# Encoder: state in 32x32 diagonal blocks, and another order of keys, states and values

### What is the reference?

```python
N_LAYER, N_HEAD, D_MODEL, D_FF = (6, 16, 128, 512)
D_HEAD = D_MODEL // N_HEAD          # 8
M_FEAT = 2 * D_MODEL // N_HEAD      # 16
CHUNK = 128

def _favor_phi(x, omega):
    x = x * D_HEAD ** (-0.25)
    u = jnp.einsum('bhsd,dm->bhsm', x, omega)
    nrm = 0.5 * jnp.sum(x * x, axis=-1, keepdims=True)
    phi = jnp.concatenate([jnp.exp(u - nrm), jnp.exp(-u - nrm)], axis=-1)
    return phi * M_FEAT ** (-0.5)

def _causal_linear_attention(Qp, Kp, V):
    ...
    kv = jnp.einsum('bhclm,bhcld->bhcmd', Kc, Vc)
    ksum = Kc.sum(axis=3)
    kv_pre = jnp.cumsum(kv, axis=2) - kv
    ks_pre = jnp.cumsum(ksum, axis=2) - ksum
    scores = jnp.einsum('bhcim,bhcjm->bhcij', Qc, Kc)
    scores = jnp.where(mask, scores, 0.0)
    num = jnp.einsum('bhcij,bhcjd->bhcid', scores, Vc) + jnp.einsum('bhcim,bhcmd->bhcid', Qc, kv_pre)
    den = scores.sum(-1) + jnp.einsum('bhcim,bhcm->bhci', Qc, ks_pre)
    out = num / (den[..., None] + ATT_EPS)

# per layer
q, k, v = proj(Wq[l], bq[l]), proj(Wk[l], bk[l]), proj(Wv[l], bv[l])
a = _causal_linear_attention(_favor_phi(q, omega[l]), _favor_phi(k, omega[l]), v)
h1 = _layer_norm(out + a @ Wo[l] + bo[l], g1[l], be1[l])
y = relu(h1 @ W1[l] + bf1[l]) @ W2[l] + bf2[l]
out = _layer_norm(h1 + y, g2[l], be2[l])
```

### What does the change do?

The prefix state is formed as sixteen 32x32 products instead of four 128x128 products, is masked as 128x128 elements instead of 128x512, and is applied with 32 rows of it against 32 rows of the query features instead of 128 against 128. On TensorE, `states` moves ahead of the first `up`, and `turn_keys` ahead of `turn_hidden`. On ScalarE, `turned_keys` comes first, then `turned_hidden`, then the attention output of the last tile. On VectorE, `normalise(i, 1)` moves behind `attention_sum` and `value`. The rest of the diff makes the mask from `pm`, which has for each of its two columns a one in the rows of that head of the pair.

```diff
@@ -278,7 +278,7 @@
         bks = s.sb("bks", [P, nlayers])
         beb = s.sb("beb", [P, 2, D])
         cm = s.sb("cm", [P, P])
-        bm = s.sb("bm", [P, 4, 2, 2, DH])
+        bm = s.sb("bm", [P, 2, 2, DH])
         mhalf = s.sb("mhalf", [P, TILES])
 
         xT = s.sb("xT", [P, G])
@@ -292,7 +292,7 @@
         vx = s.sb("vx", [P, 2, TILES, NH, 32])
         vc = s.sb("vc", [P, 2, 2, NH // 2, 32])
         kt = s.sb("kt", [P, 2, 2, P])
-        st = s.sb("st", [P, 2, 2, P])
+        st = s.sb("st", [P, 4, 32])
         sm = s.sb("sm", [P, 2, 4, 4, P])
         osb = s.sb("osb", [P, 2, 4, 2, 32])
         oT = s.sb("oT", [P, 8, 32])
@@ -470,8 +470,9 @@
                                             skip_group_check=True)
                     if t % 2:
                         for r in range(4):
-                            ins = pe.matmul(where[r], st[:, t // 2, f, 32 * r:32 * r + 32],
-                                            qf[:, b, f, t * P:(t + 1) * P], start=False, stop=True,
+                            rows_r = slice(32 * r, 32 * r + 32)
+                            ins = pe.matmul(where[r], st[rows_r, t // 2 * 2 + f, :],
+                                            qf[rows_r, b, f, t * P:(t + 1) * P], start=False, stop=True,
                                             skip_group_check=True)
                 ins.then_inc(av_done, 1)
 
@@ -540,8 +541,10 @@
                 pe.wait_ge(kt_ready, it + 1)
                 for j in range(2):
                     for f in range(2):
-                        ins = pe.matmul(b_a[:, (2 * j + f) * P:(2 * j + f + 1) * P], kt[:, j, f, :],
-                                        vc[:, it % 2, j, 4 * f:4 * f + 4, :], start=True, stop=True)
+                        for r in range(4):
+                            ins = pe.matmul(b_a[32 * r:32 * r + 32, (2 * j + f) * 32:(2 * j + f + 1) * 32],
+                                            kt[:, j, f, 32 * r:32 * r + 32], vc[:, it % 2, j, 4 * f + r, :],
+                                            start=True, stop=True)
                 ins.then_inc(st_done, 1)
 
             def out_projection(it):
@@ -586,10 +589,11 @@
             def iteration(i):
                 att, nxt, prev, ffn = valid(i), valid(i + 1), valid(i - 1), valid(i - 2)
 
+                if att:
+                    states(i)
                 if ffn:
                     up(i - 2, 0)
                 if att:
-                    states(i)
                     combine(i, 0)
                 if ffn:
                     up(i - 2, 1)
@@ -632,10 +636,10 @@
                     combine(i, 3)
                 if nxt:
                     scores(i + 1, 0)
+                if nxt:
+                    turn_keys(i + 1)
                 if prev:
                     turn_hidden(i - 1)
-                if nxt:
-                    turn_keys(i + 1)
 
             pe.wait_ge(masks_ready, 8)
             for i in range(-1, last + 2):
@@ -725,12 +729,12 @@
                     features(i + 1, kf, 1)
                 if prev:
                     normed(i - 1)
+                if nxt:
+                    turned_keys(i + 1)
+                if prev:
+                    turned_hidden(i - 1)
                 if att:
                     output(i, 3)
-                if prev:
-                    turned_hidden(i - 1)
-                if nxt:
-                    turned_keys(i + 1)
 
             act.wait_ge(w.cols_in, 16)
             act.wait_ge(consts_ready, 5)
@@ -751,8 +755,8 @@
             def state(it):
                 dve.wait_ge(st_done, it + 1)
                 dve.tensor_tensor(
-                    st[:, :, :, :].rearrange("p i f c -> p (i f) c"), b_a[:, :].rearrange("p (i c) -> p i c", i=4),
-                    bm[:, :, :, :, :].rearrange("p a k j d -> p (a k j d)").unsqueeze(1).to_broadcast([P, 4, P]),
+                    st[:, :, :], b_a[:, 0:P].rearrange("p (i c) -> p i c", i=4),
+                    bm[:, :, :, :].rearrange("p k j d -> p (k j d)").unsqueeze(1).to_broadcast([P, 4, 32]),
                     ALU.mult).then_inc(st_ready, 1)
 
             def normalise(it, t):
@@ -845,11 +849,12 @@
                     query(i + 1)
                 if att:
                     mask(i, 2)
-                    normalise(i, 1)
                 if prev:
                     attention_sum(i - 1)
                 if nxt:
                     value(i + 1)
+                if att:
+                    normalise(i, 1)
                 if prev:
                     moments(i - 1, 0, h, h_ready, stats1, var1_ready)
                 if att:
@@ -864,10 +869,10 @@
             dve.tensor_tensor(own[:, 1, 0:8], own[:, 0, 0:8], own[:, 0, 8:16], ALU.add).then_inc(dve_const, 1)
             dve.tensor_reduce(pm[:, :], hm[:, :].rearrange("p (a j) -> p j a", j=2), AX.X, ALU.add
                               ).then_inc(consts_ready, 1)
+            dve.wait_ge(consts_ready, 1)
             for kind in range(2):
-                dve.tensor_scalar(bm[:, :, kind, :, :],
-                                  hm[:, :].rearrange("p (a b) -> p a b", a=4).unsqueeze(3).to_broadcast([P, 4, 2, DH]),
-                                  1.0 / MF, None, ALU.mult).then_inc(consts_ready, 1)
+                dve.tensor_scalar(bm[:, kind, :, :], pm[:, :].unsqueeze(2).to_broadcast([P, 2, DH]), 1.0 / MF, None, ALU.mult
+                                  ).then_inc(consts_ready, 1)
             dve.wait_ge(dve_const, 1)
             dve.tensor_scalar(own[:, 1, 8:16], own[:, 1, 0:8], -1.0, None, ALU.mult).then_inc(dve_const, 1)
             dve.wait_ge(dve_const, 2)
```

### What does the profiler show before the change?

One profiled execution on the slowest core, in us unless ns is written; L12 is line 12 of the kernel. 1 busy time (PEld: TensorE's weight loads), 2 busy tenths in 40 slices (PEclk: granted clock), 3 DMA queues, 4 the chain that ended last, 5 costly groups with the idle time before them and its releaser, 6 DMA issues. The chain is left out here.

```text
span 2631.3 us, 66592 instructions
## 1 busy us (share of the span) xinstructions
PE 2236.9 (85%) x28016; PEld 1480.5 (56%) x28016; DVE 1750.6 (67%) x4306; ACT 1087.0 (41%) x2036; POOL 982.8 (37%) x881
## 2 busy tenths in 40 slices
PE   1899999999999999999999779999657777688598
PEld 0566666666666666666666546666435555433365
DVE  2677777777777777777777445555477773278576
ACT  3344444344444444344443333333233432365465
POOL 2244545454544545445544511010132220276211
PEclk9999999999999999999999889999868875799799
DMA  4000000000000000100000000000000000200000
GB/s 150 1 2 2 1 2 2 1 2 2 1 2 2 1 2 2 49 2 2 1 2 2 1 1 1 1 1 1 0 2 4 4 4 4 90 0 1 5 13 17
DMA packets 13784, 25.12 MB, mean 10 GB/s; under 512 B 2224, under 2 KB 10800, under 8 KB 12720
## 3 DMA queue, kind: packets, MB, share of 16 engines
q1 hardware_dynamic: 13488, 20.87, 2.2%
HBM read 18.77 MB, written 2.10 MB: 8 GB/s over the span
## 5 line engine op out<-in xcount | busy, mean ns | idle before, releaser
L747 DVE TENSOR_TENSOR enc_sm<-enc_b_sc,enc_cm 128x2048 f32<-128x2048 f32 x192 | 440.0, 2292 | 201.2 <-PE enc_b_sc L453 200.9
L580 PEld LDWEIGHTS enc_b_a<-wts_mats,enc_hid 128*128 128x128 f32 x1536 | 195.9, 193 | 72.9 <-issue 57.5
L569 PE MATMUL enc_b_b<-enc_h1T,wts_mats 128*128 128x512 f32 x384 | 214.6, 641 | 23.2 <-ACT enc_h1T L700 21.6
L468 PE MATMUL enc_b_o<-enc_sm,enc_vx 128*32 128x128 f32 x6144 | 226.7, 277 | 7.5 <-DVE enc_sm L747 7.4
L657 ACT ACTIVATE enc_hid<-enc_b_b,wts_cols 128x512 f32<-128x512 f32 x192 | 131.9, 687 | 236.7 <-PE enc_b_b L569 236.7
L453 PE MATMUL enc_b_sc<-enc_qx,enc_kf 32*128 32x256 f32 x3072 | 220.0, 400 | 2.5 <-DVE enc_sm L747 1.3
L580 PE MATMUL enc_b_a<-wts_mats,enc_hid 128*128 128x128 f32 x1536 | 213.7, 283 | 0.0
L468 PEld LDWEIGHTS enc_b_o<-enc_sm,enc_vx 128*32 128x32 f32 x6144 | 159.3, 110 | 93.2 <-issue 87.4
L453 PEld LDWEIGHTS enc_b_sc<-enc_qx,enc_kf 32*128 32x128 f32 x3072 | 138.7, 184 | 94.3 <-issue 71.5
L1193 DVE TENSOR_TENSOR moe_hid<-moe_b_v,moe_act 128x512 f32<-128x512 f32 x128 | 88.4, 691 | 147.2 <-ACT moe_act L1113 147.2
L1113 ACT ACTIVATE moe_act<-moe_b_g 128x512 f32<-128x512 f32 x128 | 76.5, 597 | 219.3 <-PE moe_b_v L1068 219.2
(11 more groups left out here) (348 smaller groups left out, 5174.8 us busy)
## 6 DMA issues: line engine op xcount, KB each, us to landing
wts_mats<-in_enc_mats SPq DMA_DIRECT2D x6, 768.0 KB, 10.8
fir_tz<-in_dlt_long SPq DMA_DIRECT2D x4, 1024.0 KB, 9.2
wts_rows<-in_enc_rows SPq DMA_DIRECT2D x6, 448.0 KB, 10.9
top_resid<-in_x SPq DMA_DIRECT2D x8, 256.0 KB, 5.1
wts_mats<-in_moe_up SPq DMA_DIRECT2D x1, 2048.0 KB, 8.8
out_y<-moe_row SPq DMA_DIRECT2D x8, 256.0 KB, 2.3
wts_mats<-in_moe_down SPq DMA_DIRECT2D x1, 1024.0 KB, 10.8
late_up<-in_moe_up SPq DMA_DIRECT2D x1, 576.0 KB, 11.0
```

Of the source, the lines that this page charges most:

```text
L468: ins = pe.matmul(where[r], vx[:, b, t, 8 * f + 2 * r + par, :], sm[:, t % 2, r, 2 * f + par, :], start=(f == 0 and par == 0), stop=(par = ...
L569: pe.matmul(b_b[:, :], mats[:, layer(it), C_W1 + f * P:C_W1 + (f + 1) * P], h1T[:, :], start=True, stop=True).then_inc(hid_done, 1)
L580: ins = pe.matmul(b_a[:, t * D:(t + 1) * D], hid[:, f, t * P:(t + 1) * P], mats[:, layer(it), C_W2 + f * D:C_W2 + (f + 1) * D], start=(f = ...
L747: dve.tensor_tensor(sm[:, t % 2, :, :, :], b_sc[:, :, :].rearrange("p r (j i) -> p r j i", j=4), cm[:, :].unsqueeze(1).unsqueeze(1).to_bro ...
```

### How long did it take before?

| | us |
|---|---|
| time, median of 3 runs | 2635.78 (2635.03 to 2636.39) |
| the profiled execution, its own time | 2633.05 |
| span of its profile | 2631.3 |
| TensorE busy with matmuls in the span | 2236.9 (85%) |
| VectorE busy | 1750.6 (67%) |
| ScalarE busy | 1087.0 (41%) |
| GpSimd busy | 982.8 (37%) |
| 1000.56 to 1030.20: span of one iteration | 29.64 |
| the same: TensorE / VectorE / ScalarE / GpSimd busy | 27.59 / 22.02 / 12.47 / 14.64 |
| granted TensorE clock from 500 to 1000 us | 1.00 |

### What was expected?

TensorE was taken to set the encoder's time, busy 27.59 of 29.64 us per iteration. Gains of 1.27 + 0.3 + 0.0 to 0.1, less 0.1, make about 1.55 us, times 47 is 73 us: 2563 us, range 2545 to 2592.

### Did it help?

New time over old: 0.9839, so faster.

| | before | after |
|---|---|---|
| time, median, us | 2635.41 | 2592.19 |
| ratio, 95% interval | | 0.9839 (0.9822 to 0.9856) |
| profiled span, us | 2631.3 | 2589.6 |
| one iteration of the encoder, us | 29.64 | 28.66 |
| TensorE busy from 500 to 1000 us | 465.64 (93%) | 486.50 (97%) |

The kernel is 43.2 us faster, 1.6%, 0.2 us above the upper end of the forecast range and well short of the 73 us that the forecast had. An iteration is counted from one start of the query exponents to the next (1000.32 and 1028.98 in the trace after). It is 0.98 us shorter, and 47 of them give 46 us, so the gain lies in the encoder's steady state. From 500 to 1000 us the granted clock is 1.00 in both kernels.

The account below looks back on a forecast made before the run.

Parts of the forecast that it names:

- the 73 us: Whole kernel: about 1.55 us saved per encoder iteration, times 47, giving 2563 us.
- The forecast term: Query exponents' wait for the values' copy: moving VectorE's normalise chain behind sum and values removes 1.27 us per iteration.
- applying the state keeps 128 moving columns and costs the same: Odd combines on TensorE: applying the prefix state in 32x32 blocks was to cost no extra time.
- The cost of forming the states: States on TensorE: 32 small weight loads, sized by the combine's 0.81 us against 1.05, save 0.0 to 0.1 us.
- the forecast's number: Gap before the first feed-forward matmul: states' product fills 0.3 of 0.43 us, with a new short wait for keys' copy.
- The last mask on VectorE: Before the combine that needs it: hardly any slack left, so 0.1 us per iteration was taken off the gain.
- its strongest way to a slower kernel: States on TensorE: 32 loads and matmuls not overlapping take 3.5 us, giving 2681 us; chance of slower 0.04.

### Why the time fell by 43 us and not by 73

**The main cause of the gain was called right.** TensorE sets the encoder's time. Before, it stood still for 1.27 us of each iteration, because VectorE did a tile's normalise chain ahead of the attention sum and the values that the next matmuls needed. With the chain behind them the wait is gone: from the last scores to the query exponents it is 1.29 us instead of 2.42. With that move alone undone in the changed kernel, it took 2644.55 us instead of 2592.19, 52.4 us more and 8.5 us more than the kernel before (2636.02). The forecast term was 1.27 us per iteration and the trace shows 1.13.

**The step that failed is "applying the state keeps 128 moving columns and costs the same".** It costs 0.40 us more in each of two odd combines of an iteration, 0.80 us or some 38 us in all. With the state applied over 128 rows again and all else as changed, the kernel took 2553.47 us, 38.7 us less and 82.6 us faster than the kernel before, more than the 73 us of the forecast. Had this step held, the result would have been better than the forecast. The cost is in the change of tile shape, not in the matmuls. The values' products use tiles of 128 rows by 32 columns, the state's of 32 by 32, and the combine alternates between them. With the same small matmuls grouped, so that there is one extra change of shape instead of three, the combine took 1.58 us instead of 1.85 and the kernel 2567.78 us. None, one and three extra changes give 1.45, 1.58 and 1.85 us, so 0.13 us each, and at each the weight loads pause 0.20 us. The Trainium skill, page "TensorEngine Tiling (Array Packing)", section "Tiling Modes", says that a change of tiling mode drains TensorE, and this case agrees, with a cost of 0.13 us a time. The Trainium skill, same page, section "Restrictions and Gotchas", says that different row tiles cannot access one PSUM bank at the same time; here the four row tiles write to one bank, each to 32 partitions of its own, and the kernel with the grouped matmuls leaves no cost for that.

**The cost of forming the states was sized wrongly, the other way.** The forecast took 32 small weight loads at the pace of the combine's (0.81 us for 32) and expected 0.0 to 0.1 us less than 1.05. But in the combine each load stands beside a matmul of 128 moving columns; the states' 32 loads, beside matmuls of 32, took 0.35 us. From the states' start to the next start it is 0.27 us where it was 0.98, if the matmuls behind them have the same tile shape (seen with the small blocks alone and every order as before). The Trainium skill, page "TensorEngine Tiling (Array Packing)", section "Performance Considerations", gives each matmul an overhead of about 60 cycles. An estimate from that page of the Trainium skill at 2.4 GHz, the level that the granted clock of 1.00 stands for, is 0.8 us for the 32 matmul rows, or 0.4 us for the program's 16 matmuls; the trace has 0.27 us, so the overhead is not paid one after another across four tiles.

**The keys' order alone brought the forecast's number, in part by luck, and beside the small states it cost time.** The forecast gave it 0.3 us per iteration, out of the 0.43 us that the feed-forward matmul waited for the hidden state. Alone, with the 128x128 states, it brought 18.9 us or 0.40 us per iteration, 2617.91 us. Only 0.18 us of that is the wait, which went from 0.43 to 0.25. Another 0.25 us was not in the forecast: before, the hidden state's transposes stood first behind the scores, waited for ScalarE and started 1.33 us after the scores' start; the keys' transposes start after 1.08. Beside the small states the order costs 8.0 us: with VectorE's order as before in both, the kernel took 2644.55 us with it and 2636.59 us without. The 0.25 us is no gain there, since with the slower odd combine the transposes start after 1.08 us in the old order too. And the order puts the keys' transposes and copy first, so the hidden state's copy ends 3.03 us after the scores' start (1007.25 to 1010.28) instead of 2.55 (1008.58 to 1011.13, in the kernel with the small blocks alone). Long states fill that time. Short ones leave 0.21 us of waiting behind them and 0.25 us before them. The forecast added both terms as if each had a gap of its own.

**Two dangers that the forecast named did not come.** The last mask on VectorE, for which it took off 0.1 us, held nothing up in the changed kernel, with 0.29 us to spare, so that term was nothing. Nor did small tiles fail to overlap, its strongest way to a slower kernel: the states' 32 matmul rows took 0.27 us from start to start and not 3.5, and with the small blocks alone the kernel took 2636.59 us, no different from before.

The sum as measured, per iteration: 1.13 gained at the values, 0.66 gained from scores to first combine by the small states and the keys' order together, 0.80 lost in the odd combines, 0.99 in all. The forecast had 1.27, 0.3 to 0.4, a loss of 0.1 and 1.55. The 73 us became 43 because small tiles were put between tiles of another shape, some 38 us. The 0.98 us between the two iterations times 47 are 46 us; where the last 3 us went was not followed.

### What carries over to other kernels?

Where TensorE bounds the kernel, count the changes of tile shape and not only matmuls and columns: each cost 0.13 us here, as much as a 128-column float32 matmul row in these groups (1.05 us for eight), and the busy times hardly show it (0.42 us for the eight rows that apply a state, instead of 0.40). Keep matmuls of one shape together, or make the small operand wide with zeros on an engine that has time, as the mask did here on VectorE (38.7 us). When two parts of a change fill or shorten the same gap, price them together: the keys' order gained 18.9 us alone, the small blocks changed nothing alone, and with both, VectorE's order left as it was, the kernel was 8.5 us slower than before.

### What did the runs show that was not expected?

Sixteen small products of 32 columns, as 32 weight loads and 32 matmul rows in four column tiles, took 0.27 us from their start to the next one, and their listed busy time of 0.46 us overstates that, since it runs to the modelled end of the last one. The pause at a change of shape stands in the trace only as "0.20 <-issue" ahead of the weight loads. Such a bracket is no proof of a cost, since one of 0.21 us also stands inside the query exponents, where no shape changes, so the start-to-start distances of the matmuls have to be compared to see it. A wait that is there anyway can hide part of a new cost: with the small blocks alone, 0.25 us of the 0.80 us that the odd combines grew by was covered by a wait for ScalarE that vanished.
